# Inputs of a recurrence: another order of the second half's work, and where its diagonals are sent

## The diff under test

In the second half, all products for B and C now stand behind the first turn of delta*x, and the split and turn of B stand ahead of the last one. VectorE makes the -|z| of tiles 1 to 3 ahead of the first low part ("rest") of delta*x. ScalarE scales the skip diagonals earlier, takes the exponentials and logarithms in another grouping, and ends its block with an Exp on one column. The diagonals of batches 2 and 3 are sent from the SyncE program of the recurrence, behind its first two loads. No operation on a tile is left out.

```diff
--- before.py
+++ after.py
@@ -134,7 +134,7 @@
         self.rstd = sb("ln_rstd", [P, B * TT])
         self.mhalf = sb("minus_half", [P, B * TT])
         self.half = sb("plus_half", [P, B * TT])
-        self.warmed = sb("table_results", [P, 4])
+        self.warmed = sb("table_results", [P, 8])
         self.warm = 0
         self.sq, self.ss, self.ms, self.rms = (
             sb(f"m_{n}", [P, B * TT]) for n in ("rstd_sq", "mean_sq", "mean_sq_eps", "rms"))
@@ -1308,10 +1308,10 @@
                     eng.wait_ge(keep.bc_out, 16)
                     keep.load_c(eng, 0)
                     eng.wait_ge(keep.diag.zeroed, 16 * 2 * B)
-                eng.wait_ge(bt_r, 2 * i + 2)
-                for b in range(2 * i, 2 * i + 2):
-                    keep.diag.write(eng, b, keep.bT)
                 if i == 0:
+                    eng.wait_ge(bt_r, 2)
+                    for b in range(2):
+                        keep.diag.write(eng, b, keep.bT)
                     eng.wait_ge(keep.diag.written, 16 * 4)
                     eng.wait_ge(sk_ps, 2 * KE)
                     keep.load_m(eng, 0)
@@ -1418,11 +1418,10 @@
             delta_out(1, 0, KE)
             eng.wait_ge(d1_r, 2)
             keep.turn(eng, 0, D1)
-            states(1, 1, 2)
+            states(1, 1, KE)
             keep.turn(eng, 1, D1)
-            states(1, 2, KE)
+            turn_b(1)
             keep.turn(eng, 2, D1)
-            turn_b(1)
 
         @block.scalar
         def _(eng):
@@ -1487,9 +1486,9 @@
                     else:
                         eng.activation(ez[:, e, :], az[:, e % 2, :], ACT.Exp, scale=-1.0).then_inc(ez_r, 1)
 
-            def logs(i):
-
-                for e in range(KE):
+            def logs(i, lo, hi):
+
+                for e in range(lo, hi):
                     u = KE * i + e
                     eng.wait_ge(ez_r, u + 1)
                     if u >= 2:
@@ -1519,22 +1518,24 @@
             exps(0, 1, KE)
             eng.activation(keep.A[:, :], a_log, ACT.Exp).then_inc(a_ready, 1)
             keep_bt(0)
+            for e in range(KE):
+                eng.activation(keep.skip[:, e, :], nm.ident[:, :], ACT.Copy, scale=w_d[:, e:e + 1])
             keep_d1(1)
-            logs(0)
+            logs(0, 0, KE)
             keep.repeat(eng, 0)
             keep.repeat(eng, 1)
-            exps(1, 0, 1)
+            exps(1, 0, 2)
             keep.high(eng, 0, D1)
+            exps(1, 2, 3)
             keep.repeat(eng, 2)
-            exps(1, 1, 2)
+            exps(1, 3, KE)
+            keep_bc(1)
             keep.high(eng, 1, D1)
-            exps(1, 2, KE)
+            logs(1, 0, 2)
             keep.high(eng, 2, D1)
-            for e in range(KE):
-                eng.activation(keep.skip[:, e, :], nm.ident[:, :], ACT.Copy, scale=w_d[:, e:e + 1])
-            logs(1)
-            keep_bc(1)
+            logs(1, 2, KE)
             keep_bt(1)
+            nm.load_table(eng, ACT.Exp)
 
         @block.vector
         def _(eng):
@@ -1622,13 +1623,13 @@
             delta(0, 0, 2)
             parts_of_z(0, 1)
             delta(0, 2, KE)
+            parts_of_z(1, KE)
             keep.low(eng, 0, D1)
-            parts_of_z(1, 2)
+            b_low(1)
             keep.low(eng, 1, D1)
-            parts_of_z(2, KE)
+            delta(1, 0, 2)
             keep.low(eng, 2, D1)
-            delta(1, 0, KE)
-            b_low(1)
+            delta(1, 2, KE)
 
 
 class Diagonals:
@@ -1776,6 +1777,8 @@
         def _(eng):
             keep.load_c(eng, 2)
             keep.load_m(eng, 1)
+            for b in range(2, B):
+                keep.diag.write(eng, b, keep.bT)
             eng.wait_ge(keep.bc_out, 32)
             eng.wait_ge(keep.diag.written, 16 * 2 * B)
             for m in range(3, 2 * B):
```

## What the kernel has to compute

```python
x = silu(conv(x @ W_in.T) + conv_b)
A = -exp(A_log)                                  # 512 x 16
delta = softplus(x @ W_d1.T @ W_d2.T + b_d2)     # softplus(z) = max(z, 0) + ln(1 + exp(-|z|))
Bt, Ct = x @ W_Bm.T, x @ W_Cm.T                  # 16 columns each
h = exp(delta * A) * h + (delta * x) * Bt        # at each step
y = (h * Ct).sum(over the 16)
```

## Where the time went without the edit

| | |
|---|---|
| median of 3 runs | 840.87 us (840.38 to 841.74) |
| profiled execution, its own time | 839.56 us |
| span of its profile | 837.8 us |
| instructions in the profile | 14687 |
| busy: PE, DVE, ACT, POOL | 730.3, 533.3, 418.2, 339.1 us |
| mean granted clock of TensorE, of full speed | 0.937 |
| granted clock at 344 to 357, 357 to 370.4, 370.4 to 390 us | 1.00, 0.52, 0.72 |

### One profiled run, no edit

One profiled execution on the slowest core, in us unless ns is written; L12 is line 12 of the kernel. 1 busy time (PEld: TensorE's weight loads), 2 busy tenths in 40 slices (PEclk: granted clock), 3 DMA queues, 4 the chain that ended last, 5 costly groups with the idle time before them and its releaser, 6 DMA issues. The chain is left out here.

```text
span 837.8 us, 14687 instructions
## 1 busy us (share of the span) xinstructions
PE 730.3 (87%) x5232; PEld 584.6 (70%) x5232; DVE 533.3 (64%) x1061; ACT 418.2 (50%) x865; POOL 339.1 (40%) x238
## 2 busy tenths in 40 slices
PE   5889998554999679729999999987899999999997
PEld 4667776353888655226777777756788888888886
DVE  5755554756677687549999999856534444444443
ACT  3534454674354155668777777443433333333331
POOL 2610030311044412109998989821133333333432
PEclk9989999676899879958999999999799999999999
DMA  9940000000000000566261701001133434334311
GB/s 330 346 167 2 1 2 2 0 2 0 1 1 1 1 1 1 107 114 141 43 160 35 169 23 31 1 1 58 57 102 108 111 103 116 108 111 110 109 44 51
DMA packets 32132, 60.09 MB, mean 72 GB/s; under 512 B 11147, under 2 KB 20619, under 8 KB 30924
## 3 DMA queue, kind: packets, MB, share of 16 engines
q1 hardware_dynamic: 32076, 59.35, 25.5%
HBM read 57.96 MB, written 9.78 MB: 81 GB/s over the span
## 5 line engine op out<-in xcount | busy, mean ns | idle before, releaser
L1871 DVE TENSOR_TENSOR_SCAN m_h<-m_decay,m_u 128x256 f32<-128x256 f32 x256 | 152.3, 665 | 13.3 <-ACT m_decay L1803 8.0
L1803 ACT ACTIVATE m_decay<-m_deltaT,m_A 128x256 f32<-128x256 f32 x256 | 109.1, 497 | 39.4 <-DVE m_h L1871 39.3
L2193 POOL TENSOR_TENSOR e_act<-e_gated,e_share_rows 128x512 f32<-128x512 f32 x48 | 78.8, 1643 | 121.8 <-DVE e_gated L2362 121.8
L1839 POOL TENSOR_TENSOR m_h<-m_h,m_C 128x1024 f32<-128x1024 f32 x48 | 113.4, 2384 | 34.2 <-DVE m_h L1871 34.2
L2362 DVE TENSOR_TENSOR e_gated<-e_silu,e_up 128x512 f32<-128x512 f32 x56 | 38.5, 688 | 108.4 <-ACT e_silu L2327 81.4
L1908 PE MATMUL m_u<-m_b_diag,m_dxT 128*128 128x256 f32 x512 | 82.2, 306 | 5.9 <-PEq L1264 4.0
L2327 ACT ACTIVATE e_silu<-e_gate 128x512 f32<-128x512 f32 x56 | 33.6, 600 | 101.8 <-PE e_gate L280 101.8
L1908 PEld LDWEIGHTS m_u<-m_b_diag,m_dxT 128*128 128x128 f32 x512 | 69.4, 198 | 18.4 <-issue 13.5
L1933 PE MATMUL m_y<-m_h,identity 64*64 64x256 f32 x512 | 69.6, 392 | 0.3 <-ACT m_y_crossed_sb L1811 0.2
L1933 PE MATMUL m_y_crossed<-m_h,identity 64*64 64x256 f32 x512 | 69.6, 392 | 0.0
L280 PE MATMUL e_out<-e_weights_high,e_act_high 128*128 128x256 f32 x224 | 63.5, 283 | 0.8 <-DVE e_act_low L2398 0.8
(11 more groups left out here) (371 smaller groups left out, 1908.0 us busy)
## 6 DMA issues: line engine op xcount, KB each, us to landing
e_weights<-in_experts SPq DMA_DIRECT2D x28, 384.0 KB, 4.2
diag_scratch<-in_zeros SPq DMA_DIRECT2D x8, 1025.0 KB, 24.2
m_b_diag<-diag_scratch SPq DMA_DIRECT2D x32, 256.0 KB, 10.4
m_C<-c_scratch SPq DMA_DIRECT2D x6, 1024.0 KB, 9.6
e_share_rows<-share_scratch SPq DMA_DIRECT2D x16, 384.0 KB, 3.8
e_share_rows<-share_scratch SPq DMA_DIRECT2D x16, 256.0 KB, 3.9
m_wide<-c_scratch SPq DMA_DIRECT2D x2, 1024.0 KB, 11.9
e_share_rows<-share_scratch SPq DMA_DIRECT2D x16, 128.0 KB, 3.3
```

Of the source, the lines that this page charges most:

```text
L1803: a = eng.activation(dec[:, k % ND, n, :], keep.delta[:, e, b * S:(b + 1) * S], ACT.Exp, scale=keep.A[:, s:s + 1])
L1839: eng.tensor_tensor(hb[:, k % NB, :, :], hb[:, k % NB, :, :], keep.C[m % 3][:, q % 2, :, :], ALU.mult).then_inc(p_r, 1)
L1871: h = eng.tensor_tensor_scan(hb[:, k % NB, n, :], dec[:, k % ND, n, :], inputs[:, n, :], 0.0, ALU.mult, ALU.add)
L2193: eng.tensor_tensor(AC[:, h, :], GU[:, h, :], rows, ALU.mult).then_inc(ac_r.sem, 1)
```

## Expected

The serial stretch between the inputs' block and the VectorE-bound recurrence was taken to set the time: block end 8.2 us earlier, plus 0.9 for the table load, minus 0.8 for hand-offs, gives 840.87 - 8.3 = 832.6 us, range 830.6 to 836.2.

## On the chip

Faster: a run takes 1.2% less time than it did.

| | before | after |
|---|---|---|
| median | 840.62 us (4 runs, 837.36 to 841.74) | 830.76 us (4 runs, 827.02 to 832.5) |
| ratio, 95% interval | | 0.9876 [0.9849, 0.9904] |
| profiled execution, its own time | 839.56 us | 832.18 us |
| span of its profile | 837.8 us | 830.4 us |
| first write of C issued | 334.60 us | 338.13 us |

The kernel is faster by 1.24%, with an interval of 0.96 to 1.51%: 10.4 us of 840.87 us, which makes 830.4 us by the ratio (828.2 to 832.8 us by the interval). The busy times of the engines hardly move (PE 730.3 to 733.4 us, DVE 533.3 to 532.7 us, ACT 418.2 us in both); the time comes from waits.

The account below looks back on a forecast made before the run.

Parts of the forecast that it names:

- the serial tail between two blocks: Between the inputs' block and the recurrence: engines mostly idle, so the order sets the time; first scan at 373.49 us.
- the recurrence moves as a whole: Recurrence after the inputs' block: bound by VectorE, 136.14 of 140 us busy, so it only shifts in time.
- end of the inputs' block: End of input preparation: the new order, laid out with the rows' durations, ends the block about 8.2 us earlier.
- the hidden table load: ScalarE at the recurrence's start: its 1.28 us table load, moved into the block before, brings about 0.9 us more.
- taken off for hand-offs: Whole sum of the new order: 0.8 us subtracted from the gain for hand-offs, leaving 8.3 us.
- B's rows: Second half of the inputs' block: B's chain of about 2.6 us (364.4 to 367.0) goes into delta-chain gaps.
- The waits for absolute values: ScalarE's exponentials in the inputs' block: they no longer wait 1.62 and 2.14 us for VectorE's -|z|.
- The other side: SyncE's sends ahead of later C and diagonal loads stall the recurrence over 8.3 us; near 843 us, slower chance 0.03.
- TensorE's granted clock: Experiments' rival for the recurrence: clock 0.71 before, 0.90 after at 370 to 390 us gives the gain; no chance stated.

## Afterwards

### Why the prediction had the cause and missed the size

**The main cause.** The gain is the serial tail between two blocks, the preparation of the inputs and the recurrence: the time from the inputs' first write of C to the first scan of the recurrence (the stretch, below) was 38.89 us before and is 28.88 us after, 10.01 us less. It fell because the sends (SyncE's four issues that write B of batches 2 and 3 to the diagonals), B's low part, turn and copy, and the exponentials' waits for -|z| no longer stand at the end of the chain; each of these put back alone lengthens the stretch by 2.70 to 5.41 us, and the scalings of the skip diagonals by 1.06 us. The recurrence itself gives 0.62 us more (178.79 to 178.17 us), together 10.63 us; the timed ratio 0.9876 is 10.4 us. That this tail sets the time was forecast and was shown, and so, to within 0.62 us, was that the recurrence moves as a whole. The forecast was 8.3 us of gain and 832.6 us, with a range of 830.6 to 836.2 us; from 840.87 us the ratio gives 830.4 us, 0.2 us under the range. The interval of that time, 828.2 to 832.8 us, still holds the forecast, so how far the sum fell short rests on the two traces more than on the timing.

**The sum, term by term.**

| term | forecast | the two traces |
|---|---|---|
| end of the inputs' block, from the first write of C | 8.2 us earlier | 35.21 to 26.23 us: 8.98 |
| start of the next block behind that end | 0 | 0.65 to 0.26 us: 0.39 |
| start of the next block to the first scan (the hidden table load) | 0.9 | 3.03 to 2.39 us: 0.64 |
| taken off for hand-offs | -0.8 | 0 |
| recurrence | 0 | 0.62 |
| sum | 8.3 | 10.63 |

**The step that failed: the 0.8 us taken off for hand-offs.** The forecast laid the new order out to a block's end 8.2 us earlier, added 0.9 us for the table load, and then took 0.8 us off. Nothing in the trace of before asked for that, and the hand-off between the blocks became cheaper, not dearer: 0.26 us instead of 0.65 us. Without it the same sum is 9.1 us and 831.8 us. The order had already been laid out with waits and whole durations, and its landmarks were late, not early. Shifted by the 3.53 us by which the first write of C lies later in the profile after, the absolute values end at 352.6 us (forecast 353), B's turn at 356.4 (357), the last logarithm at 359.1 (360), the last delta at 360.1 (361), the table load with its Exp at 360.8 (361.6). Part of this is overlap: ScalarE began its next operation 0.63 us after an exponential of 0.72 us (354.80 and 355.43 us), 0.09 us before that one ended. The Trainium skill, "ScalarE: Activation LUTs", "What ACT_TABLE_LOAD costs", states an overlap of about 93 ns between activations; the trace agrees with 0.09 us. Two more terms were short: the block's end by 0.78 us, as these landmarks show, and the recurrence, put at nothing, by 0.62 us, of which the closing Exp makes about 0.5 us.

**The parts of the change.** Each was undone alone in the kernel after. With the sends back the stretch grew by 5.41 us, with the absolute values back between the low parts by 4.10 us, with the rows of B and C back behind the logarithms by 2.70 us, with the skip scalings back by 1.06 us. These make 13.27 us, more than the 10.01 us of all: one part left undone also spoils what another gains. For the sends the runs show how; for the rest it was not separated. The forecast gave the sends 2.77 us and B's rows 2.6 us. For the rows this was about right. For the sends it is right only in the kernel before, where moving them alone took 3.18 us out; behind the earlier rows the same four issues take 6.50 us, while the loads of diagonals and C are still moving. The trace of before already had that price: the first half's four sends took 6.39 us there, behind the first load of C. The waits for absolute values, 1.62 and 2.14 us in the forecast, were worth 4.10 us; a third one, of 0.66 us at 357.29 us, stood in the trace of before too and was left out.

**The hidden table load** was forecast at 0.9 us, on the ground that the first scan waits for the decays. That ground failed: in the kernel after the first scan is released by TensorE's first product. Without the closing Exp the stretch stays at 28.85 us, since the block then ends 0.70 us earlier, and only the recurrence is 0.53 us longer, where its 21st scan waits 0.58 us for a product. So the load's hiding was worth about 0.5 us, by another wait than the forecast's. The Trainium skill, "ScalarE: Activation LUTs", "What ACT_TABLE_LOAD costs", gives 1283 ns for a load and about 1380 ns more for a drain. The trace agrees with the first (1.28 us) and shows no second: ScalarE's copy ended at 358.57 us, the load ran from 358.59 us, and the first logarithm began at 359.88 us.

**The other side.** The forecast feared that the sends, in front of later loads, would stall the recurrence. That did not come: the sends there took 11.04 us to issue (373.42 to 384.46 us), but the next load of C, which by the program waits for its buffer, was issued only at 404.57 us, 37.56 us behind the first scan (38.09 us before). Nor did TensorE's granted clock make the gain: it was 0.90 instead of 0.71 at 370 to 390 us, but with the sends alone moved the recurrence stayed at 178.72 us, and in no kernel was it under 177.86 us.

### What to carry to other kernels

Where blocks end for all engines together, find the engine whose last instruction ends last, a DMA issue included, and move that out first, then look at the next one: parts on one chain are worth more or less according to what else has moved. Send DMA issues that nobody needs yet from the next block; here four of them took 2.77 us with no load moving and 6.10 to 11.04 us behind loads. Look for the price of a step in a place like the new one: the first half's sends would have given it. Don't take a margin off a sum that was laid out with waits and full durations; put it into the range. Compare profiles from a common landmark, since a stage far away can shift all later times, here by 5.31 us, from one execution to the next.

### What was not expected of the hardware

The same four sends of 16 KB took 2.77 us to issue on SyncE while no load was moving (the kernel before), 6.50 us behind about 3 MB of loads (the kernel after with the sends put back), and 11.04 us behind 3 MB more in the recurrence (the kernel after); a single one of them took up to 5.02 us there. The next block began 0.65 us behind the end of SyncE's last DMA issue, where that ended the block (before: 369.81 to 370.46 us; with the sends put back: 368.07 to 368.72 us), but 0.26 to 0.28 us behind the last operation of ScalarE or VectorE where that ended it (after, with the sends moved alone, and without the closing Exp). The first attention, 300 us ahead of the change, shifted all later times: one and the same maximum of scores in it (the 76th instruction of VectorE) began between 60.18 and 65.49 us in the eight profiles, with granted clocks at 40 to 60 us of 0.91 and 0.58 in these two; at the first write of C the spread was 6.55 us.
